# Fewer multiplications of ones behind attention's last maximum, and a store moved behind the last maxima

## The edit

Before, one multiplication of ones stood in each step from NS on in which nothing of the last batch's tail is done: steps 0 to 7, 16 and 20 behind NS. Now steps 0 and 1 have one, step 2 has five, and steps 3 to 7, 16 and 20 have none. The store of batch 6's finished rows (`store_x`, issued by SyncE in `after`) moves from step NS + 1 to step NS + 3, and `load_max` of the last unit is in step NS + 2, so the two change places in the queue. The store waits for the rows to be finished, in both kernels.

```diff
-              65, 65, 65, 65, 66, 66, 66), scatter=(64, 65, 66, 67, 68, 69, 70, 71), store=65, load=16)
+              65, 65, 65, 65, 66, 66, 66), scatter=(64, 65, 66, 67, 68, 69, 70, 71), store=67, load=16)
...
-AGAIN = (1, 3, 18, 2, 14, 3, 9, 12, 44, 6, 28, 40, 6, 3)
+AGAIN = (1, 3, 18, 2, 14, 3, 9, 12, 44, 6, 28, 40, 6, 3, 5)
...
-                if n >= NS and j - LATE < NS and n - NS not in OUT_SEL + OUT_BEGUN + OUT_PROJ + (OUT_SEL[0] + 1,):
-
-                    again(AGAIN[0])
+                if NS <= n < NS + 3:
+
+                    again(AGAIN[14 if n == NS + 2 else 0])
```

## What the kernel has to compute

```python
x = x + 0.5 * ffn(layernorm(x), w_switch, b_switch, w1, b1, w2, b2)
x = x + attn(layernorm(x), wq, wk, wv, wproj, g_rms)
x = x + 0.5 * ffn(layernorm(x), w_switch, b_switch, w1, b1, w2, b2)
# attn, after rms norm and rope of q and k:
scores = jnp.einsum('bhtd,bhsd->bhts', qh, kh) * scale + 1.0
attn = jax.nn.softmax(scores, axis=-1)
y = jnp.einsum('bhts,bhsd->bhtd', attn, vh)
y = y.transpose(0, 2, 1, 3).reshape(B, T, C)
return y @ wproj.T
```

## The kernel as it stood

| | before |
|---|---|
| median of 3 runs | 2152.18 us |
| lowest, highest | 2148.09, 2154.19 us |
| profiled execution, its own time | 2156.22 us |
| its span in the profile | 2154.3 us |
| TensorE (PE) busy | 2077.9 us, 96% of the span |
| VectorE (DVE) busy | 1725.6 us, 80% |
| ScalarE (ACT) busy | 1684.0 us, 78% |
| mean granted clock of TensorE | 0.986 |

### One profiled run, no edit

How to read it: one execution, slowest core, us unless ns; L and a number is a source line. 1 busy time by engine, 2 the same in 40 slices (tenths; PEclk the granted TensorE clock), 3 DMA queues, 4 the chain that set the end, 5 groups by cost and what they waited for, 6 DMA issues and landing times.

```text
span 2154.3 us, 39634 instructions
## 1 busy us (share of the span) xinstructions
PE 2077.9 (96%) x14658; PEld 1073.5 (50%) x14658; DVE 1725.6 (80%) x2558; ACT 1684.0 (78%) x3255; POOL 987.9 (46%) x1221
## 2 busy tenths in 40 slices
PE   5799999999999999999999999999999999999997
PEld 4588975433444444444444444444444333236987
DVE  7776769988879888987988798888879889436774
ACT  5566647888888898988898898989888888755664
POOL 5786438652751672285067227614840201104542
PEclk9899999999999999999999999999999999899999
DMA  7454414345443444335433434435442425203331
GB/s 252 140 188 171 148 59 84 70 102 113 80 88 74 96 93 96 70 91 123 74 77 81 101 64 94 110 78 86 76 108 46 88 42 119 61 4 129 118 130 57
DMA packets 137857, 208.94 MB, mean 97 GB/s; under 512 B 30527, under 2 KB 95295, under 8 KB 137408
## 3 DMA queue, kind: packets, MB, share of 16 engines
q1 hardware_dynamic: 129792, 189.14, 36.9%
q0 software_dynamic: 7680, 16.87, 2.5%
q10 hardware_dynamic: 192, 0.39, 0.1%
HBM read 128.87 MB, written 72.01 MB: 93 GB/s over the span
## 4 chain that ended last, share of the span: by engine, by line
PE 71%; DVE 9%; issue 2%; DMA 1%; ACT 1%; SPq 1%; POOL 0%; another core or an unknown queue 0%; POOLq 0%; ACTq 0%; DVEq 0%
PE PS L1146 22%; PE PS L1129 17%; PE PS L1112 13%; PE PS L1019 6%; DVE NMX L2402 5%; PE PS L1083 3%; PE PS L826 2%; PE PS L981 1%; PE PS L983 1%; PE PS L982 1%; PE PS L961 1%; PE PS L963 1%; PE PS L962 1%; PE PS L1154 0%; DVE ST L1782 0%
## 5 line engine op out<-in xcount | busy, mean ns | idle before, releaser
L2402 DVE TENSOR_REDUCE NMX<-PS 128x1 f32<-128x1024 f32 x1024 | 1222.0, 1218 | 192.9 <-PE PS L1112 178.4
L1560 ACT ACTIVATE PB<-PS 128x512 f32<-128x512 f32 x2048 | 1104.0, 604 | 148.4 <-PE PS L1129 111.6
L1129 PE MATMUL PS<-QF,KF 51*128 51x512 f32 x2048 | 772.8, 457 | 5.5 <-ACT R L1523 2.2
L1112 PE MATMUL PS<-KF,QF 49*128 49x512 f32 x2048 | 726.4, 442 | 8.8 <-DVE NMX L2402 7.2
L1146 PE MATMUL PS<-PB,V 128*17 128x512 f32 (+1 forms) x5768 | 584.6, 477 | 0.0
L1129 PEld LDWEIGHTS PS<-QF,KF 51*128 51x128 f32 x2048 | 317.0, 185 | 419.1 <-ACT PB L1560 220.9
L1112 PEld LDWEIGHTS PS<-KF,QF 49*128 49x128 f32 x2048 | 310.5, 184 | 161.6 <-DVE NMX L2402 90.8
L1146 PEld LDWEIGHTS PS<-PB,V 128*17 128x17 f32 x5768 | 95.7, 95 | 235.6 <-issue 162.8
L2039 DVE TENSOR_TENSOR HLR<-HL,HHR 128x512 fp32r<-128x512 f32 x128 | 92.1, 720 | 87.2 <-ACT HHR L1476 79.5
L981 PE MATMUL PS<-W2H,HLR 128*128 128x256 f32 x512 | 143.0, 279 | 0.0
L983 PE MATMUL PS<-W2H,HHR 128*128 128x256 f32 x512 | 141.7, 277 | 0.0
(11 more groups left out here) (351 smaller groups left out, 3107.1 us busy)
## 6 DMA issues: line engine op xcount, KB each, us to landing
W<-in_w SPq DMA_DIRECT2D x32, 1024.0 KB
QF<-qs SPq DMA_DIRECT2D x186, 128.0 KB
KF<-qs SPq DMA_DIRECT2D x186, 128.0 KB
qs<-HI SPq DMA_DIRECT2D x64, 256.0 KB, 2.1
qs<-R1R SPq DMA_DIRECT2D x62, 256.0 KB, 2.3
QX<-x2d SPq DMA_DIRECT2D x8, 1024.0 KB, 5.4
out_x<-QX SPq DMA_DIRECT2D x8, 1024.0 KB, 5.0
YT<-YU SPq DMA_DIRECT2D x124, 64.0 KB, 3.9
```

The costliest lines, as they stand in the source:

```text
L1112: m = e.matmul(PS[:, 2 * i + half, :], QF[k][at:at + ROWS_S, p * SEQ + ti * 128:p * SEQ + ti * 128 + 128], KF[k][at:at + ROWS_S, p * SEQ + ...
L1129: e.matmul(PS[:, bank, :], KF[k][at:at + ROWS_ST, p * SEQ + sbk * 128:p * SEQ + sbk * 128 + 128], QF[k][at:at + ROWS_ST, p * SEQ + th * 51 ...
L1560: e.activation(PB[j % 3][:, h * 512:(h + 1) * 512], PS[:, place["e", tile], :], ACT.Exp).then_inc(e_out, 1)
L2402: e.tensor_reduce(NMX[:, u % 2, at:at + 1], PS[:, 2 * i:2 * i + 2, :], AX.XY, ALU.max, negate=True).then_inc(s_max, 1)
```

## Expected

Half-clock TensorE was taken to bound the steps behind attention's last maximum; ScalarE would at full clock. Five steps falling from 17.3 to 10.5 to 11.5 us gain 6 to 7, otherwise 2 to 3; forecast 2146.0 us, 2141 to 2152.

## Measured

About level: a run takes 0.28% less time than it did.

The changed kernel takes 2146.26 us, the median of 22 runs (2140.03 to 2150.64), against 2152.55 us of the kernel before (2145.31 to 2158.00). The ratio is 0.9972 with a 95% interval of 0.9964 to 0.9980; on 2152.55 us that is 6.0 us less, 4.3 to 7.7. Single executions of one kernel lie up to 13 us apart, so one pair of profiles does not give the gain. The profiled execution after took 2148.84 us, its span is 2147.0 us.

What follows compares the result with a forecast made beforehand.

Steps and rivals of the forecast that it cites:

- the case in which the clock holds: Steps behind attention's last maximum: if the hole closes enough and the clock holds, gain 6 to 7 us; 6 chances in 10.
- The half clock: TensorE behind its idle 1.58 us: granted clock 0.50, 1.2 GHz, so TensorE bounds the step at 3.83 us.
- The step on the hole's cause: TensorE idles 1.58 us ahead of the fourth step, then runs slowly; multiplications added in the third step lie in that idle time.
- the late start of the last unit: Store moved behind the four loads of the maxima, which take 4.34 us to issue: last unit can start earlier than 1865.4.
- The four added multiplications cost nothing: Third step: they lie in TensorE's idle 1.58 us, covering some 0.9 to 1.2 us of it at full clock.
- The removed multiplications: One fewer a step: at low clock 0.61 us each, so four give back about 2.4 us even if the clock falls.
- Two later ones: Two later multiplications of ones taken out: 0.2 to 0.3 us each at most.
- The length of the five steps: Steps from 1861.65 to 1878.98: 10.5 to 11.5 us in place of 17.3 us if the clock holds.
- ScalarE's 2.0 us a step: Four exponentials a step need 2.0 us; at full clock ScalarE sets the step, some 2.1 to 2.3 us with gaps.
- The way to a slower kernel: TensorE waits for ScalarE, clock stays low over six projection steps, about 1.6 us more each; about 2160 us; slower 0.09.

## Review

### Why the prediction came out right, and which steps of it did not

**The main cause is the store's place in the queue; the multiplications add little to it.** The kernel before issued the 1 MB store of batch 6's rows ahead of the four small loads of the last unit's maxima, on SyncE's queue. The loads landed so late that TensorE waited 2.17 and 2.11 us for them in two repeated profiles, and its granted clock then fell from 1.00 to 0.50. With the store moved behind the loads and nothing else changed, the kernel took 2146.60 us against 2152.72 us (ratio 0.9974, 0.9960 to 0.9989), its clock stayed at 1.00, and the stretch from the transpose of the last maxima to the first product of the last projection, here called the tail, took 17.19 us in place of 25.53, 20.96 and 25.28 us in three profiles of the kernel before. The full change took 2146.26 us against 2152.55 us (ratio 0.9972, 0.9964 to 0.9980) and 16.21 us in the tail. With the multiplications changed and the store left where it was, the kernel took 2148.28 us (ratio 0.9987, 0.9973 to 1.0001). The intervals of the two halves of the change overlap, so it is the profiles that tell them apart: with the store moved the wait was gone, with the multiplications alone 1.62 us of it were left.

**The clock fell behind each long wait and behind no short one.** In the four profiles in which TensorE stood idle for 1.58, 1.62, 2.11 or 2.17 us in these steps, the granted clock went to 0.50 between 1.2 and 1.6 us after TensorE resumed. In the four with no idle time over 0.58 us it stayed at 1.00. The Trainium skill, TensorE: Matmul & The Clock Gate, Part 1, says that the clock has two states, 1.2 and 2.4 GHz, set by how busy TensorE has recently been. The profiles show both in these steps, 0.50 behind the waits and 1.00 elsewhere in the tail.

The Trainium skill, DMA: Bandwidth & Descriptors, section "Queues, rings and completion order", says that SyncE and ScalarE each own one row of rings over the same 16 DMA engines, and that on each of these engines descriptors are consumed in ring order. The store and the loads are both issued by SyncE, so by this rule they share rings. The traces fit it, though they do not show the rings: behind the whole store the loads took 4.02 us to issue and TensorE's wait for them ended 8.93 us behind the transpose; behind one eighth of the store it was 2.73 us and 7.36 us.

**The forecast of time and size held.** The prediction was 2146.0 us, with the case in which the clock holds as the likeliest and a gain of 6 to 7 us; the measured gain is 6.0 us (4.3 to 7.7), and the clock held at 1.00 through the tail. The half clock was the right lever: at half clock a step took 3.83 us, at full clock with the same work 2.18 us. That the number came so close is partly luck, as the next steps show.

**The step on the hole's cause failed.** The prediction took the idle 1.58 us ahead of the fourth step as the thing to fill. That idle time followed a stall of ScalarE of 2.71 us, which two further profiles of the same kernel did not show. The hole that repeats is one step later, at the last unit's first product, where TensorE waits for the loads of the maxima. The prediction did name the late start of the last unit, but only as a further help.

**"The four added multiplications cost nothing" failed.** Behind a store that is out of the way there is no hole. With one in place of five, the tail was 15.34 us against 16.21 us: they cost 0.87 us, and the kernel took 2144.24 us, which whole runs can't tell from the full change. With the store left ahead, the five did not close the hole either: 1.62 us of waiting remained and the clock still fell.

**The removed multiplications were worth less than 2.4 us.** That figure, 0.61 us for each of four, held only at half clock. At full clock, with the store behind the loads in both kernels, taking the five of the fourth to the eighth step out took the tail from 17.19 to 15.34 us, 1.85 us or 0.37 us each; with the four added ones it was 16.21 us, so the change in the multiplications as a whole gave 1.0 us. Two later ones were forecast at 0.2 to 0.3 us each at most. From the first product of the last projection to the last selection product it was 36.80 or 36.81 us in the five profiles with them and 36.48 or 36.49 us in the three without, 0.3 us for both.

**The length of the five steps was overestimated.** They were put at 10.5 to 11.5 us in place of 17.3 us, on the view that ScalarE's 2.0 us a step would set the pace. From the fourth step's first score product to the first projection product it took 10.81 us after the change and 19.18 us before. Of this 1.85 us belong to the step behind the five, as read before the change (1878.98 to 1880.83 us), so the five took about 9.0 us, an estimate. With the store moved alone and the multiplications in place they took 1875.87 - 1865.06 = 10.81 us, inside the range that was forecast for them without the multiplications. TensorE ran ahead of ScalarE at first, by the six banks it may fill in this kernel, and came to ScalarE's pace of 0.50 us for an exponential only near the end.

**Two misses offset each other.** The tail was 9.3 us shorter in the pair of profiles, more than the 6 to 7 us forecast, but whole runs gained 6.0 us. The tail of the kernel before was 20.96 us in one profile of three, so the one profile that the prediction rested on showed more to gain than the typical execution seems to have. Three profiles are too few to give the mean.

**The way to a slower kernel did not come.** TensorE had no wait over 0.1 us up to the first projection product after the change, and the granted clock was 1.00 from there through the steps with projections.

### What to carry to other kernels

A DMA that nobody needs soon can cost time by its place in the queue: look for the small load that a later engine waits for, and see what is issued ahead of it and what that in turn waits for. When a profile shows a hole, profile the same kernel again before filling it, as one of the two waits seen here was gone in the next two profiles. Look for the wait's cause before adding work to hold the clock up; here four of them cost 0.87 us of TensorE's tail once the wait was gone.

### What the runs showed that was not expected

- Waits of nearly the same length give tails of very different length: behind 2.17 us of waiting the granted clock was 0.50 for 3.4 us, behind 2.11 us for 13.6 us, though TensorE was busy all that time; the tails were 20.96 and 25.28 us. This difference of 4.3 us, and falls of the clock elsewhere, may be part of why single executions of the kernel before lie between 2143 and 2159 us; no run isolates it.
- A wait of 1.62 us was followed by half the clock for about 3.4 us, one of 0.58 us by none, each in one profile.
- The stall of 2.71 us on ScalarE in the first profile of the kernel before has no cause that the traces name. The profile puts it down to a score product of TensorE, but TensorE's last one had ended 1.27 us before the stall did. It was not seen in any of the seven other profiles.
